# The mixer and expert pass in another order of work on every engine

## The edit

Every engine's work of a turn is put in a new order. The product with We moves from near the end of the turn to its head (`we_mms(m + 2)`), with the copy `mixed` at the head on ACT, and the mixer product moves from the middle to near the end. The expert products are issued tile by tile, the two halves in alternation for the last two pairs, and the last pair is read by DVE and ACT in the next turn. DVE runs the gate steps in blocks of 9, 6 and 2 instead of one by one between other instructions; the last two, which use the tanh, run at the head of the next turn. `xw` is made one turn after `xc`, and `xb` one turn after POOL's factors, where both were in one turn. The semaphores of the expert products and of POOL's sums become one for each half, and there is one more turn at the end. No arithmetic is added or taken away.

Cut to the new orders, the waits of the expert products and of We, and the gate (the helpers of the new bodies hold the instructions of the old ones):

```diff
--- before.py
+++ after.py
@@ -1106,7 +1106,9 @@
...
+        ex_mm = [sem(f"ex_mm{h}") for h in range(HALVES)]
+        sum_s = [sem(f"sum_s{h}") for h in range(HALVES)]
         out_s = [sem(f"out_s{u}") for u in range(2)]
 
...
@@ -1179,48 +1181,66 @@
...
             def body(m, u):
+                sum_half(m - 1, u - 1, 1, 0)
+                with_ln_b(m + 3, u + 3)
+                sum_half(m - 1, u - 1, 1, 1)
+                with_out_b(m + 4, u + 4)
+                sum_half(m - 1, u - 1, 1, 2)
+                factors_c(m + 4, u + 4)
+                sum_half(m, u, 0, 0)
+                sum_half(m, u, 0, 1)
+                factors_e(m + 2, u + 2)
+                sum_half(m, u, 0, 2)
 
             pipeline(pool, body, FIRST, LAST + 1, LOOP0, LOOP1, U)
...
@@ -1298,156 +1318,202 @@
...
+            def route(n, u, start, end):
+                if inside(n, NM):
+                    for k in range(start, end):
+                        route_step(n, u % 2, k)
+
+            def combine(n, u, p):
...
+            def weigh(n, u):
...
+            def resid(n, u):
...
+            def low(n, u):
...
             def body(m, u):
+                route(m, u, *(15, ROUTE))
+                weigh(m + 3, u + 3)
+                combine(m - 1, u - 1, 3)
+                stats_c(m + 4, u + 4)
+                combine(m, u, 0)
+                resid(m + 2, u + 2)
+                low(m + 1, u + 1)
+                combine(m, u, 1)
+                aggr_c(m + 4, u + 4)
+                stats_e(m + 2, u + 2)
+                route(m + 1, u + 1, *(0, GAP))
+                combine(m, u, 2)
+                aggr_e(m + 2, u + 2)
+                route(m + 1, u + 1, *(GAP, 15))
+
+            pipeline(dve, body, FIRST, LAST + 1, LOOP0, LOOP1, U)
...
-            def scale_pair(m, b, p):
...
+            def scale(n, u, p, i):
+                if not inside(n, NM):
+                    return
+                t = 2 * p + i
+                act.wait_ge(ex_mm[1], (n * PAIRS + p) * 2 + i + 1)
+                if t == 0:
+                    upto(act, route_s, n + 1, ROUTE)
...
+            def high(n, u):
...
+            def mixed(n, u):
...
+            def norm_e(n, u):
...
             def body(m, u):
+                mixed(m + 2, u + 2)
+                scale(m - 1, u - 1, 3, 0)
+                scale(m - 1, u - 1, 3, 1)
+                norm_e(m + 1, u + 1)
+                scale(m, u, 0, 0)
+                high(m + 1, u + 1)
+                scale(m, u, 0, 1)
+                scale(m, u, 1, 0)
+                scale(m, u, 1, 1)
+                gelu(m + 3, u + 3)
+                scale(m, u, 2, 0)
+                scale(m, u, 2, 1)
+                norm_c(m + 4, u + 4)
+                tanh(m + 1, u + 1)
+
+            pipeline(act, body, FIRST, LAST + 1, LOOP0, LOOP1, U)
...
@@ -1479,67 +1545,86 @@
...
+            def experts(n, u, p, half, i):
+                if not inside(n, NM):
+                    return
+                t, b = 2 * p + i, u % 2
+                if not (isinstance(n, int) and n == 0 and p == 0):
+                    if half == 0:
+                        pe.wait_ge(ex_s, (n * PAIRS + p) * 8 - 1 + i)
+                    else:
+                        pe.wait_ge(scaled_s, (n * PAIRS + p) * 2 - 1 + i)
+                ws = slice(half * 512, (half + 1) * 512)
+                split3(pe, psE[i][:, half, :], xh[b][:, t, :], xl[b][:, t, :], ewh[:, ws], ewl[:, ws]
+                       ).then_inc(ex_mm[half], 1)
+
...
+            def we_mms(n, u):
+                if not inside(n, NM):
+                    return
+                upto(pe, mT_s, n + 1)
+                upto(pe, route_s, n - 1, ROUTE)
+                upto(pe, t3_s, n)
...
             def body(m, u):
+                we_mms(m + 2, u + 2)
+                experts(m, u, 0, 0, 0)
+                experts(m, u, 0, 0, 1)
+                experts(m, u, 0, 1, 0)
+                experts(m, u, 0, 1, 1)
+                turn(m + 1, u + 1)
+                experts(m, u, 1, 0, 0)
+                experts(m, u, 1, 0, 1)
+                experts(m, u, 1, 1, 0)
+                experts(m, u, 1, 1, 1)
+                route_mms(m + 1, u + 1)
+                experts(m, u, 2, 0, 0)
+                experts(m, u, 2, 1, 0)
+                experts(m, u, 2, 1, 1)
+                experts(m, u, 2, 0, 1)
+                experts(m, u, 3, 1, 0)
+                mix_mms(m + 3, u + 3)
+                experts(m, u, 3, 0, 0)
+                experts(m, u, 3, 0, 1)
+                experts(m, u, 3, 1, 1)
+
+            pipeline(pe, body, FIRST, LAST + 1, LOOP0, LOOP1, U)
```

More of the change, by code:

```diff
@@ L1196, in body @@
-            def body(m, u):
[L1197 to L1223, removed]
@@ new lines, in factors_c, with factors_e @@
+            def factors_c(n, u):
+                if inside(n, NM):
+                    factors(n, mvc, mvc_s, TWICE_MUL, TWICE_ADD, nmc, nmc_s, vc, vc_s, rsc[u % 2], rsc_s, bsc[u % 2],
+                            bsc_s, xc_s)
+            def factors_e(n, u):
+                if inside(n, NM):
+                    factors(n, mve, mve_s, 1.0, EPS_LN, nme, nme_s, ve, ve_s, rse[u % 2], rse_s, bse[u % 2], mre_s,
+                            xe_s)
+                    upto(pool, mre_s, n + 1)
+                    pool.tensor_tensor(bse[u % 2][:], bse[u % 2][:], one[:], ALU.add).then_inc(bse_s, 1)
@@ new lines, in sum_half @@
+            def sum_half(n, u, h, step):
+                if not inside(n, NM):
+                    return
+                x, hs, before = scaled[h], slice(h * WID, (h + 1) * WID), n * SUMS
+                if step == 0:
+                    pool.wait_ge(scaled_s, n * TILES + (h + 1) * TILES // 2)
+                    pool.tensor_tensor(x[:, :, 0:2, :], x[:, :, 0:2, :], x[:, :, 2:4, :], ALU.add
+                                       ).then_inc(sum_s[h], 1)
+                elif step == 1:
+                    pool.wait_ge(sum_s[h], before + 1)
+                    pool.tensor_tensor(x[:, :, 0, :], x[:, :, 0, :], x[:, :, 1, :], ALU.add).then_inc(sum_s[h], 1)
+                else:
+                    pool.wait_ge(sum_s[h], before + 2)
+                    pool.wait_ge(ex_s, n * 4 * TILES + (h + 1) * 2 * TILES)
+                    pool.tensor_tensor(acc[u % 2][:, hs, :], acc[u % 2][:, hs, :], x[:, :, 0, :], ALU.add
+                                       ).then_inc(sum_s[h], 1)
@@ new lines, in with_out_b @@
+            def with_out_b(n, u):
+                if not inside(n, NM):
+                    return
+                q = u % 4
+                pool.wait_ge(t2_in[q], (n - q) * 8 + 32)
+                upto(pool, t3_s, n - 1)
+                for h in range(HALVES):
+                    hs = slice(h * WID, (h + 1) * WID)
+                    last = pool.tensor_tensor(t2e[u % 2][:, hs, :], t2[q][:, hs, :],
+                                              out_b[:, h, :].unsqueeze(1).to_broadcast([P, WID, P]), ALU.add)
+                last.then_inc(t2e_s, 1)
@@ L1256, in _, with route_step @@
             dve.wait_ge(fold_v, FOLDED)
-            def route(m, a, n):
+            def route_step(m, a, n):
                 wide = [P, TILES, EXPERTS]
@@ L1299, in route @@
                 ins.then_inc(route_s, 1)
-            def body(m, u):
[L1302 to L1378, removed]
-                    upto(dve, mve_s, m + 3)
-                    for t in range(TILES):
-                        last = dve.bn_stats(state[:, t, :], t3[q][:, t, :])
-                    last.then_inc(state_s, 1)
@@ L1384, in _ @@
-            pipeline(dve, body, FIRST, LAST, LOOP0, LOOP1, U)
+            def route(n, u, start, end):
+                if inside(n, NM):
+                    for k in range(start, end):
+                        route_step(n, u % 2, k)
+            def combine(n, u, p):
+                if not inside(n, NM):
+                    return
+                b = u % 2
+                for e in range(4):
+                    for i in range(2):
+                        t = 2 * p + i
+                        if e == 0:
+                            dve.wait_ge(ex_mm[0], (n * PAIRS + p) * 2 + i + 1)
+                        else:
+                            dve.wait_ge(ex_s, (n * PAIRS + p) * 8 + 2 * (e - 1) + i + 1)
+                        if p == 0 and e == 0 and i == 0:
+                            upto(dve, t3_s, n + 1)
+                            upto(dve, route_s, n + 1, ROUTE)
+                            need(dve, out_s[b], n - b, 16)
+                        dve.scalar_tensor_tensor(
+                            acc[b][:, t, :], psE[i][:, 0, e * P:(e + 1) * P], gate[b][:, t, e:e + 1],
+                            (acc[b] if e else t3[u % 4])[:, t, :], ALU.mult, ALU.add).then_inc(ex_s, 1)
@@ new lines, in stats_c, with aggr_c @@
+            def stats_c(n, u):
+                if not inside(n, NM):
+                    return
+                q = u % 4
+                dve.wait_ge(t2_in[q], (n - q) * 8 + 32)
```

(140 more changed lines are left out.)

150 lines of the change are left out of this document (38 added, 112 removed).

## The program it belongs to

```python
# layer 1, conv: grid MLPs are linear over the 256 positions of a 16x16 grid
x = x + L1_conv(_ln_c(x), ...)       # layernorm, ln_w, ln_b, gelu, W1, W2, W3 (+ biases), We, be
t = _to_tokens(x)
t = t + L1_ffn(_ln_t(t), ...)

def L1_ffn(x, router_w, router_b, expert_w, expert_b):   # 8 experts, 2 of them used
    router_probs = softmax(x @ router_w + router_b)
    top_p, top_i = top_k(router_probs, 2)
    top_p = top_p / sum(top_p)
    expert_out = einsum('bnd,edc->bnec', x, expert_w) + expert_b
    return sum over the two picked experts of top_p * expert_out
```

## Baseline

| What | us |
|---|---|
| Time, median of 3 runs (lowest to highest) | 4024.43 (4022.95 to 4026.64) |
| The profiled execution, its own time | 4025.29 |
| Its span in the profile | 4023.5 |
| Busy in the span: PE, DVE, ACT, POOL | 3523.4, 3398.4, 3197.1, 3051.5 |
| Mean granted clock of PE (1 is full) | 0.961 |
| One turn of the mixer pass (POOL's `nmc` starts at 3200.92 and at 3224.96) | 24.04 |

### Profiler output for the unedited kernel

How to read it: one execution, slowest core, us unless ns; L and a number is a source line. 1 busy time by engine, 2 the same in 40 slices (tenths; PEclk the granted TensorE clock), 3 DMA queues, 4 the chain that set the end, 5 groups by cost and what they waited for, 6 DMA issues and landing times. The chain is left out here.

```text
span 4023.5 us, 115496 instructions
## 1 busy us (share of the span) xinstructions
PE 3523.4 (88%) x29084; PEld 2791.1 (69%) x29084; DVE 3398.4 (84%) x14326; ACT 3197.1 (79%) x10376; POOL 3051.5 (76%) x3979
## 2 busy tenths in 40 slices
PE   5669999999999999999978856888888888888887
PEld 3348888888888888888866645666666666666666
DVE  8869999999999999999979755877777777777786
ACT  7869999999999999999966525777777777777776
POOL 6658888888888888888860005888888888888886
PEclk7779999999999999999989978999999999999999
DMA  8852222222222222222238980111111111111111
GB/s 261 275 179 72 76 70 79 73 74 76 73 77 70 76 73 77 76 70 79 71 133 322 418 316 19 44 48 44 43 43 45 43 43 43 47 46 43 43 40 30
DMA packets 383897, 385.01 MB, mean 96 GB/s; under 512 B 22433, under 2 KB 321441, under 8 KB 379297
## 3 DMA queue, kind: packets, MB, share of 16 engines
q1 hardware_dynamic: 383648, 382.65, 30.0%
HBM read 213.75 MB, written 168.82 MB: 95 GB/s over the span
## 5 line engine op out<-in xcount | busy, mean ns | idle before, releaser
L597 ACT ACTIVATE prob<-score,least 128x256 f32<-128x256 f32 x2048 | 1018.0, 505 | 0.1
L509 DVE CUSTOM_DVE_ANT_0 score<-psS,bias 128x256 f32<-128x256 f32 x2048 | 744.5, 420 | 52.4 <-PE psS L737 48.8
L1399 ACT ACTIVATE scaled<-psE,gate 128x128 f32<-128x128 f32 x2048 | 558.5, 393 | 45.3 <-PE psE L77 26.8
L75 PE MATMUL psE<-ewh,xh_m 128*128 128x512 f32 x1024 | 448.8, 438 | 156.0 <-DVE acc L1324 82.9
L664 PE MATMUL psT<-ident,prob 128*128 128x128 f32 x4096 | 574.9, 273 | 0.5 <-ACT probT L631 0.5
L1425 ACT ACTIVATE xc<-t,bsc,rsc 128x128 f32<-128x128 f32 x512 | 204.1, 481 | 428.5 <-POOL bsc L1180 428.5
L505 DVE COPY probT<-psT 128x512 f32<-128x512 f32 x768 | 518.3, 675 | 1.0 <-PE psT L664 0.9
L664 PEld LDWEIGHTS psT<-ident,prob 128*128 128x128 f32 x4096 | 459.7, 140 | 6.6 <-issue 0.9
L1324 DVE SCALAR_TENSOR_TENSOR acc<-psE,gate,acc 128x128 f32<-128x128 f32 x1536 | 446.6, 342 | 3.0 <-DVE acc L1324 1.5
L76 PE MATMUL psE<-ewl,xh_m 128*128 128x512 f32 x1024 | 405.7, 396 | 0.0
L77 PE MATMUL psE<-ewh,xl_m 128*128 128x512 f32 x1024 | 405.4, 396 | 0.0
(11 more groups left out here) (202 smaller groups left out, 11029.4 us busy)
## 6 DMA issues: line engine op xcount, KB each, us to landing
x<-in_x SPq DMA_DIRECT2D x64, 512.0 KB, 4.5
zt_scratch<-zt SPq DMA_DIRECT2D x64, 512.0 KB, 4.9
zT<-zt_scratch SPq DMA_DIRECT2D x256, 128.0 KB, 2.5
x_t<-in_x SPq DMA_DIRECT2D x256, 128.0 KB, 2.3
t_scratch<-t SPq DMA_DIRECT2D x256, 128.0 KB, 1.8
wx_scratch<-wx SPq DMA_DIRECT2D x64, 512.0 KB, 3.5
t1b<-t_scratch SPq DMA_DIRECT2D x64, 512.0 KB, 10.0
wxb<-wx_scratch SPq DMA_DIRECT2D x32, 1024.0 KB, 14.1
```

The costliest lines, as they stand in the source:

```text
L75: pe.matmul(out, x_h, w_h, start=True, stop=False)
L509: last = dve.tensor_tensor_reduce(out=score[a][:, t, n, :], in0=psS[n][:, t * COLS:(t + 1) * COLS], in1=bias[:, t, n, :], scale=1.0, scala ...
L597: last = act.activation(prob[v][:, t, n, :], score[v][:, t, n, :], ACT.Exp, bias=least[v][:, t, n:n + 1], scale=-1.0, accum_out=total[v][: ...
L1399: last = act.activation(scaled[t // WID][:, t % WID, e, :], psE[i][:, 1, e * P:(e + 1) * P], ACT.Identity, scale=gate[b][:, t, 4 + e:5 + e])
```

## Measured

Change in run time: -5.0%.

The changed kernel took 3826.8 us (median of 4 runs) beside 4025.53 us for the kernel before: ratio 0.9503, 95% interval 0.9484 to 0.9522. That is 199 us less; the forecast was 3900 us, 3855 to 3970. (One of the four executions took 8744 us and is left out of the ratio; the other three lie between 3823.5 and 3828.6 us, and their median is 3825.0 us.)

The account below looks back on a forecast made before the run. The prediction took DVE as nearest to full in the mixer pass: 19.7 + 2.0 = 21.7 us of work plus 0.4 us left over, 22.1 us a turn, 1.95 less over 63 turns, about 123 us: 3900 us, range 3855 to 3970.

Parts of the forecast that it names:

- Waits as the source of the gain, not work: Mixer pass: no engine is full; most of DVE's 4.3 us and POOL's 2.9 us of waits a turn lose their cause.
- PE reaches each half before DVE wants it: Expert products in the new order, followed: PE delivers each half before DVE needs it; 0.4 us left for what remains.
- The links that it named: Mixer turn of 24.04 us: set by a ring through statistics, factors, xc, xw, xb, and tanh, gate, We product.
- DVE's work of 21.7 us: DVE in a mixer turn after the change: 19.7 us of work plus 2.0 us of lost hiding, nearest to full.
- 0.4 us of leftover waits: Mixer turn after the change: 0.4 us allowed for what remains, with We's wait for the gate ending about when PE arrives.
- 22.1 us a turn: Mixer turn after the change: DVE's 21.7 us plus 0.4 us, 1.95 us less than before.
- DVE's work before: DVE in a mixer turn before the change: about 19.7 us of work, besides 4.3 us of waits.
- 2.0 us of this hiding: DVE's gate steps: fifteen steps put in blocks lose 0.13 us each, 2.0 us a turn.
- DVE as the engine nearest to full: Mixer turn after the change: DVE's work 21.7 us, next to POOL's 21 and an estimated 20 of PE.
- The way to a slower kernel: Gate blocks delay DVE's sums, We stalls PE's expert products: 26.0 us a turn, about 4150 us; slower given 0.10.

## Afterwards

### Why the prediction had the right side and too small a gain

**The main cause.** In the kernel before, four engines waited for each other in a ring that closed within one turn of 24.04 us; in the changed kernel DVE waits 0.30 us in a turn of 20.56 us. Three placements of the new order carry the gain: on PE the products of pair 2 (the third pair of tiles) ahead of the mixer product, on ACT their scale ahead of `xc`, and on PE the product with We behind all expert products of the turn. Putting back one of them in the changed kernel (3826.8 us) cost: `xc` ahead of the scale of pair 2, 4151.2 us; the mixer product ahead of pair 2, 4072.6 us; the We product one place earlier, ahead of the last expert product, 3925.1 us. Two of these undo more than the whole gain of 199 us, so the parts don't add up, as is to be expected of links of one ring; part of the 325 us and of the 246 us goes with a lower clock of PE in those orders. So each of the three is needed in the new order. That the three together are enough was not shown. Parts alone gave little in the kernel before: `xc` (with the tanh ahead of it) behind the scale of pair 2 took 3997.7 us, and with pair 2 ahead of the mixer product and of `xc`, but the We product where it was, 4057.9 us, against 4023.6 to 4025.6 us before. Of what else names the change, three parts were tried: with the halves of the last pairs in plain order the kernel took 3825.7 us and with the gate steps between other instructions again 3832.5 us; `xw` and `xb` moved to the next turn in the kernel before gave 4024.5 us, which says nothing on the new order.

**Waits as the source of the gain, not work: right.** The forecast said that DVE's 4.3 us and POOL's 2.9 us of waits a turn would mostly lose their cause. After the change DVE waits 0.30 us in a plain turn, and POOL's wait for the statistics fell from 130.8 to 2.8 us in a stretch of 1,100 us. That PE reaches each half before DVE wants it held as well: DVE's wait for the products fell from 53.4 to 11.8 us.

**The links that it named: half right.** It drew the ring through statistics, factors, `xc`, `xw`, `xb`, and tanh, gate, We product. With `xw` and `xb` alone a turn later the kernel before took 4024.5 us, so they are outside its ring. It left out the scale of pairs 2 and 3 on ACT, and the mixer product's place on PE, whose undoing costs 246 us.

**The size: the failed step is DVE's work of 21.7 us plus 0.4 us of leftover waits, 22.1 us a turn.** The plain turn measured is 20.56 us. The terms of the sum:
- DVE's work before was put at 24.04 - 4.3 = 19.7 us by taking three waits off the turn. The turn after has 20.56 - 0.30 = 20.26 us of work; less the hiding lost (1.6 us) and with the gain on `xw` (0.26 us) added back that makes 18.9 us before, 0.8 less. About half of the 0.8 us are waits: in the turn of the kernel before from 3221.45 to 3245.49 us DVE's waits add up to 4.73 us (0.88, 0.28, 1.74, 0.18 and 1.65). The rest is a remainder that no row names.
- A gate step laid between two other instructions costs less than one behind another gate step; fifteen steps in blocks were to lose 2.0 us of this hiding. Before, eight steps between eight statistics took 2.79 us; after, apart, 1.53 + 2.14 us, so 0.88 us were lost. The seven among the sums lost about 0.7 us. Together 1.6 us, not 2.0.
- `xw` went from 1.39 us (start to next start) to 1.13 us, where POOL's work no longer meets it: 0.26 us that the forecast didn't have.
- The leftover was 0.3 us instead of 0.4.

22.1 - 0.8 - 0.4 - 0.26 - 0.1 = 20.54 us. The forecast had 1.95 us a turn, over 63 turns 123 us; the plain turn fell by 3.48 us. A term that it put at nothing went the other way: the restart of the loop in every fourth turn cost 1.6 us before and 3.2 us after, 0.4 us a turn. Four turns took 97.75 us before and 85.49 us after, 3.07 us a turn; with the turns at the start it is 3.15, over 63 turns 198 us.

**DVE as the engine nearest to full: borne out, but it is not alone there.** With the gate steps laid between other instructions again DVE's work fell from 20.26 to 18.49 us a turn. A plain turn at full clock fell with it, from 20.56 to 19.72 us, so DVE's work did set the changed kernel's turn; then something else does, PE being busy for 19.44 of 19.70 us. What sets the 19.7 us was not isolated. Over the whole kernel nothing was gained (3832.5 us), because in 15 of 37 turns PE's granted clock was lower, and these took 20.5 to 24.6 us; in six of them `xw` on DVE also took up to 3.4 us instead of 1.2. How much of it is the clock's was not isolated. The forecast's sum holds no term for the clock; in the changed kernel, with 1.00 from 2800 to 3600 us, it needed none.

**The way to a slower kernel** that the forecast gave, the We product stalling at the gate with expert products behind it, is real: with We one place earlier, ahead of the last expert product, the changed kernel took 98 us more, and in the kernel before with pair 2 ahead of the mixer product and of `xc` PE stood idle at We for 2.6 us a turn, until `mT` was there. At the head of the turn the gate and `mT` come just in time; in the changed kernel's turn from 3201.62 us on, `mT` ends at 3208.30 and the gate at 3208.65, and PE starts We at 3209.11 us without a wait.

**Not tried:** the three placements together in the old order, `xw` and `xb` back in the old turn in the changed kernel, the residual sum and the last pair in the old turn, and the statistics' new place on DVE.

### What to carry to other kernels

When engines with fixed orders all have idle time, write down one turn as a ring: for each wait its releaser, and what that releaser had ahead of it, until you are back; then move work that is ready into the longest idle time and work that waits for a late input behind everything others need. Test such links by putting back one at a time in the new order, since moves made alone in the old order can show nothing (one move gained 28 us, two together lost 34 us, out of 199 us). The sum of an engine's work is a bound on the turn and no more. And when a run that should be faster is not, look at single turns and their granted clock before you drop the reason: taking 1.8 us of work off DVE shortened the turns at full clock by 0.84 us, and the kernel's time hid it.

### What the runs showed of the hardware

**PE's clock falls in some orders of the same work and makes the turn dearer.** In the changed kernel with `xc` ahead of the scale of pair 2, PE idled 4.36 us until 3228.25 us, the clock fell within that idle time, and in the 7 us after it was 0.59; over the span it was 0.915, against 0.96 in the changed kernel. The same sixteen matmuls of the mixer product took 5.24 us instead of 3.27 us, so about 2 us of a turn. The stretch from 3226 to 3228 us in the kernel before with `xc` moved alone was at 0.50, the lower level of 1.2 GHz, and the changed kernel's turn at 1.00, 2.4 GHz. The Trainium skill, "TensorE: Matmul & The Clock Gate", section "Part 1: The HAM clock gate", gives these two levels, depending on how busy PE has been; this trace agrees on the levels.

The clock fell without a long wait too. With the gate steps between other instructions it was 0.50 from 3109 to 3112 us, while no wait of PE in the 20 us before was over 0.28 us; what PE did just before were the sixteen small matmuls of the router (128x16, from 3107.07 to 3108.78 us). The changed kernel has the same matmuls in every turn and mostly kept its clock, so what lowers it in the other order is open.

**POOL's small steps take longer beside `xw` on DVE, which reads two operands from SBUF.** POOL's `bse`, 0.20 us in the kernel before (median of 64), has a median of 0.73 us in the changed kernel. It took 0.89 us where it fell into `xw` on DVE, which ran from 3208.57 for 1.22 us (timeline of POOL in the changed kernel):

```profile
3208.96 0.89 POOL L1182 TENSOR_TENSOR bse<-nme,rse 128x8 f32<-128x8 f32 x1
```

It ended at 3209.85 us, just after `xw` at 3209.79 us. In the kernel before POOL's `acc` took 2.08 us beside `xw` and 1.28 us elsewhere. The Trainium skill, "SBUF — State Buffer", section "SBUF: two separate sides", describes an exclusive lock on a port pair shared by DVE and GpSimd, which a DVE instruction with two SBUF inputs takes against a GpSimd one that reads SBUF; `bse` and `acc` agree. DVE can be the one that is held up: with the gate steps between other instructions, `xw` took 3.42 us where a sum of POOL had started just ahead of it.

```profile
3140.65 2.35 POOL L1202 TENSOR_TENSOR scaled<-scaled 128x1024 f32<-128x1024 f32 x1
3140.66 3.42 DVE L1377 TENSOR_TENSOR xw<-xc,ln_w 128x1024 f32<-128x1024 f32 x1
```

One pair does not fit: in the same kernel POOL's `rse`, the power of 1.64 us, had `xw` wholly within it, and both took their usual time:

```profile
3117.31 1.64 POOL L1179 TENSOR_TENSOR rse<-ve,mhalf_m 128x8 f32<-128x8 f32 x1
...
3117.62 1.22 DVE L1377 TENSOR_TENSOR xw<-xc,ln_w 128x1024 f32<-128x1024 f32 x1
```

**The loop's restart costs.** Once in four turns DVE is idle for some 3 us with no releaser that the profile shows:

```profile
3231.77 0.23 DVE L1315 SCALAR_TENSOR_TENSOR psD<-psD,th_m 128x64 f32<-128x64 f32 x1 [3.10 <-issue]
```

ACT (2.58 us) and PE's weight load (3.07 us) have such a gap at the same place. Four turns take 3232.33 - 3146.84 = 85.49 us from `xw` to `xw`, 3.2 us more than 4 x 20.56; before, the gap on DVE was 1.73 us and four turns took 1.6 us more than 4 x 24.04. What the engines wait for there was not tried.
